# One explicit order for linear attention and the quantised network, with the last tile's norm in its first turn

**Profiler page.** How to read it: one execution, slowest core, us unless ns; L and a number is a source line. 1 busy time by engine, 2 the same in 40 slices (tenths; PEclk the granted TensorE clock), 3 DMA queues, 4 the chain that set the end, 5 groups by cost and what they waited for, 6 DMA issues and landing times. The chain is left out here.

```text
span 926.4 us, 26347 instructions
## 1 busy us (share of the span) xinstructions
PE 780.6 (84%) x10674; PEld 444.1 (48%) x10674; DVE 704.0 (76%) x1336; ACT 457.5 (49%) x796; POOL 231.4 (25%) x194
## 2 busy tenths in 40 slices
PE   7398999989887846889997988989999688768986
PEld 3276766766666612333443433333343266435552
DVE  4455546889999869999978776788888545659994
ACT  5355666666565514656786861211111235457762
POOL 6560101001000120000006574333333100007661
PEclk9689999999998967999998988999999889889997
DMA  7200000000000002656676668787888100000000
GB/s 244 96 4 4 5 4 5 5 4 5 4 5 4 4 0 92 238 237 251 269 243 250 250 249 312 255 269 253 260 277 280 55 2 1 0 1 9 26 24 34
DMA packets 33890, 104.89 MB, mean 113 GB/s; under 512 B 4400, under 2 KB 6256, under 8 KB 33264
## 3 DMA queue, kind: packets, MB, share of 16 engines
q1 hardware_dynamic: 33200, 102.28, 31.0%
q10 hardware_dynamic: 576, 0.99, 0.3%
HBM read 53.98 MB, written 48.23 MB: 110 GB/s over the span
## 5 line engine op out<-in xcount | busy, mean ns | idle before, releaser
L1291 PE MATMUL bank<-RS,Wd 128*128 128x512 f32 x256 | 134.1, 613 | 9.4 <-DVE RS L1354 9.3
L1354 DVE TENSOR_TENSOR RS<-so_ug,bank 128x512 f32<-128x512 f32 x128 | 84.2, 673 | 25.1 <-PE bank L1277 12.8
L958 ACT ACTIVATE att_qk<-bank 128x512 f32<-128x512 f32 x128 | 66.7, 602 | 57.4 <-PE bank L728 57.4
L1256 POOL TENSOR_TENSOR so_ug<-so_ug 128x512 f32<-128x512 f32 x48 | 63.6, 1326 | 110.7 <-DMA so_ug<-hidden 110.7
L1291 PEld LDWEIGHTS bank<-RS,Wd 128*128 128x128 f32 x256 | 48.1, 195 | 60.5 <-issue 29.7
L1597 POOL TENSOR_TENSOR so_made<-so_ug 128x512 f32<-128x512 f32 x23 | 35.6, 1563 | 159.9 <-DVE bank L1800 149.3
L1621 ACT ACTIVATE so_ug<-bank,bu 128x512 f32<-128x512 f32 x80 | 54.7, 683 | 18.2 <-PE bank L57 18.1
L55 PE MATMUL bank<-Hhi,Wgh 128*128 128x512 f16 x128 | 50.0, 391 | 8.5 <-DVE so_made L1752 8.4
L1052 DVE TENSOR_TENSOR att_am<-bank,causal 128x512 f32<-128x512 f32 x32 | 22.0, 688 | 43.1 <-PE bank L765 43.0
L460 DVE TENSOR_TENSOR att_sorting<-att_sorting 128x256 f32<-128x256 f32 x103 | 49.8, 484 | 0.0
L55 PE MATMUL bank<-Hhi,Wuh 128*128 128x512 f16 x128 | 49.8, 389 | 0.0
(11 more groups left out here) (415 smaller groups left out, 1900.1 us busy)
## 6 DMA issues: line engine op xcount, KB each, us to landing
so_ug<-hidden SPq DMA_DIRECT2D x48, 768.0 KB, 4.8
hidden<-so_off SPq DMA_DIRECT2D x48, 512.0 KB, 3.0
hidden<-so_made SPq DMA_DIRECT2D x80, 256.0 KB, 2.0
so_ug<-hidden SPq DMA_DIRECT2D x16, 512.0 KB, 4.4
XT<-in_L_attn_x_dram SPq DMA_DIRECT2D x8, 256.0 KB, 7.0
out_dram<-ff_xo SPq DMA_DIRECT2D x8, 256.0 KB, 2.0
keys<-in_L_ffn_Wup_dram SPq DMA_DIRECT2D x1, 1024.0 KB, 4.9
F<-in_L_ffn_Wgate_dram SPq DMA_DIRECT2D x1, 1024.0 KB, 7.2
```

The lines of the kernel that those rows point to most:

```text
L958: nc.scalar.activation(qk[t % 2][:, r, :, :].rearrange("p a l -> p (a l)"), psF[r], ACT.Relu).then_inc(s_["fe"], 1)
L1256: nc.gpsimd.tensor_tensor(u, u, g, ALU.mult).then_inc(s_pp, 1)
L1291: nc.tensor.matmul(psY[j][:, :], Wd[:, n, :], hh[n % 4][:], start=False, stop=n == EBLK - 1).then_inc(s_dn[n % 4], 1)
L1354: nc.vector.tensor_tensor(hh[i][:], pg[four % 2][:, i if four % 2 else i // 2 * 3 + i % 2, :], psW[k % 4][:, :], ALU.mult).then_inc(s_hh[k ...
```

**Timings so far.**

| what | us |
|---|---|
| median of 3 executions | 925.78 (923.56 to 929.38) |
| profiled execution, its own time | 928.15 |
| its span | 926.4 |
| busy in the span: PE, DVE, ACT, POOL | 780.6, 704.0, 457.5, 231.4 |
| granted TensorE clock, mean of the span; window 730 to 740 | 0.934; 0.64 |
| the last tile's norm on PE: centre at 731.24, variance at 733.05 | 1.12, 2.08 |
| the last tile's norm on ACT: square, Ln, Exp, Hhi | 0.60, 0.69, 0.63, 0.81 |
| the last tile's norm on DVE: product, scale and shift, Hlo | 0.69, 0.55, 0.69 |
| first product of the last layer on PE starts | 741.80 |
| sums of the last batch copied by DVE, start | 793.11 |

**Reference program.**

```python
h = layernorm(x) * (1 + ca) + sa                 # of the 4 batches
q, k, v = split(h @ W_qkv.T)
q, k = relu(q) + 1e-6, relu(k) + 1e-6
kv = einsum('bnd,bne->bde', k, v)
z = 1 / (einsum('bnd,bd->bn', q, k.sum(1)) + 1e-6)
x = x + ga * (einsum('bnd,bde,bn->bne', q, kv, z) @ W_out.T + b_out)
h = layernorm(x) * (1 + cb) + sb
g, u = fp4(h) @ fp4(w_gate).T, fp4(h) @ fp4(w_up).T    # 128 -> 352, blocks of 16 share a scale
x = x + gb * (fp4(silu(g) * u) @ fp4(w_down).T)        # 352 -> 128
```

**Change tried.** The norm of tile 7 leaves the expert stage and is done by new functions (last_centre to last_low) in the first turn of the last layer, into the same Hhi and Hlo, with scratch buffers and banks that are idle there; waits are added where these are used next. The loops over turns are replaced by one written-out list on each of the four engines. These lists hold the same operations as before, in another order: centre and variance of a batch come earlier or later, the first tiles' fp4 of x are taken among the last batches, and GpSimd's two steps of a quantisation can be apart. The table load at the start of the last layer's ACT list is left out.

```diff
 
                 tiles(pe, tile)
-                centre(NT - 1)
-                variance(NT - 1)
...
                 tiles(act, tile)
-                normal(NT - 1, NB - 1)
 
             def on_dve(dve):
...
                                                    XT[:, cols], ALU.mult, ALU.add).then_inc(s_x, 1)
 
                 tiles(dve, tile)
-                normalise(NT - 1, NB - 1)
-                h_low(NT - 1)
...
@@ -1889,6 +1884,8 @@
                 sq, rs, xn = (tb(n, [P, ST]) for n in ("sq", "rs", "xn"))
                 names = ("one", "kv", "k", "v", "acc", "q", "qd", "kvd", "kT", "kTd", "M", "Md", "nd", "dn", "rd", "at",
                          "t", "ot", "x", "cen", "sq", "var", "ln", "rs", "xn", "h")
+                names += ("last_cen", "last_sq", "last_var", "last_ln", "last_rs", "last_xn", "last_h", "last_hi", "last_lo")
...
                         def keys_values(g):
                             upto(pe, "k", g - 1)
+                            if g == 4 * NB - 2:
+                                upto(pe, "last_hi", 1)
+                                upto(pe, "last_lo", 1)
...
 
                         def back(t):
+                            if t == 0:
+                                upto(pe, "last_ln", 1)
                             upto(pe, "at", t + 1)
...
+                        def last_centre():
+                            nc.tensor.matmul(psC, centre_w[:], XT[:, last], start=True,
+                                             stop=True).then_inc(s_["last_cen"], 1)
+
+                        def last_variance():
+                            upto(pe, "last_sq", 1)
+                            nc.tensor.matmul(psT, mean_w[:], sq[:], start=True, stop=True).then_inc(s_["last_var"], 1)
 
...
+                            if t == 0 and c == 0:
+                                upto(pe, "at", NT)
+                            if t == 0 and c == 1:
+                                upto(pe, "ln", NT)
                             till(pe, s_e2, t + 1)
                             till(pe, s_m, t * CH + c - 1)
...
-                        def last_turns():
-
...
+                        keys_values(0)
+                        keys_values(1)
+                        last_centre()
+                        keys_values(2)
+                        accumulate(0)
+                        accumulate(1)
+                        keys_values(3)
+                        accumulate(2)
+                        last_variance()
+                        accumulate(3)
+                        queries(0)
+                        turned(0)
+                        keys_values(4)
+                        projected(0)
+                        queries(1)
+                        keys_values(5)
+                        products(0)
+                        keys_values(6)
+                        queries(2)
+                        accumulate(4)
+                        back(0)
+                        keys_values(7)
+                        products(1)
+                        queries(3)
+                        centre(0)
+                        accumulate(5)
+                        accumulate(6)
+                        variance(0)
+                        accumulate(7)
+                        back(1)
...
+                        back(5)
+                        centre(4)
+                        turned(3)
+                        by_token(0)
+                        projected(3)
+                        variance(4)
+                        products(6)
+                        by_token(1)
+                        products(7)
+                        centre(5)
+                        back(6)
+                        variance(5)
+                        quantised_back(0)
+                        back(7)
+                        gate_up(0, 0)
+                        centre(6)
+                        variance(6)
+                        centre(7)
+                        by_token(2)
+                        variance(7)
+                        quantised_back(1)
+                        gate_up(0, 1)
+                        gate_up(0, 2)
+                        gate_up(0, 3)
+                        gate_up(1, 0)
...
                         def gated(t):
+                            if t == 0:
+                                upto(act, "last_lo", 1)
                             upto(act, "t", t + 1)
...
+                        def last_square():
+                            upto(act, "last_cen", 1)
+                            nc.scalar.activation(sq[:], psC, ACT.Square).then_inc(s_["last_sq"], 1)
+
+                        def last_root():
+                            upto(act, "last_var", 1)
+                            nc.scalar.activation(rs[:], psT, ACT.Ln, bias=eps_ln[:]).then_inc(s_["last_ln"], 1)
+                            upto(act, "last_ln", 1)
+                            nc.scalar.activation(rs[:], rs[:], ACT.Exp, scale=-0.5).then_inc(s_["last_rs"], 1)
+
+                        def last_high():
+                            upto(act, "last_xn", 1)
+                            nc.scalar.activation(Hhi[:, last], xn[:], ACT.Identity, bias=mod[:, 1, 0, NB - 1:NB],
+                                                 scale=mod[:, 1, 1, NB - 1:NB]).then_inc(s_["last_hi"], 1)
 
...
                         upto(act, "one", 4)
-                        order(turn)
-                        last_turns()
-                        for t in range(NT + 1):
-                            network_turn(t)
+                        values(0)
+                        values(1)
+                        last_square()
+                        values(2)
+                        values(3)
+                        last_root()
+                        turned(0)
+                        values(4)
+                        last_high()
+                        values(5)
+                        values(6)
+                        gated(0)
+                        values(7)
+                        square(0)
+                        inverse_root(0)
+                        gated(1)
+                        turned(1)
+                        values(8)
+                        modulated(0)
...
                         def normalise(t):
+                            if t == 0:
+                                upto(dve, "last_hi", 1)
                             upto(dve, "rs", t + 1)
...
+                        def last_normalise():
+                            upto(dve, "last_rs", 1)
+                            nc.vector.tensor_tensor(xn[:], psC, rs[:], ALU.mult).then_inc(s_["last_xn"], 1)
+
+                        def last_full():
+                            upto(dve, "last_xn", 1)
+                            nc.vector.tensor_scalar(ot[0][:], xn[:], mod[:, 1, 1, NB - 1:NB], mod[:, 1, 0, NB - 1:NB],
+                                                    ALU.mult, ALU.add).then_inc(s_["last_h"], 1)
+
+                        def last_low():
+                            upto(dve, "last_h", 1)
+                            upto(dve, "last_hi", 1)
+                            nc.vector.tensor_tensor(Hlo[:, last], ot[0][:], Hhi[:, last],
+                                                    ALU.subtract).then_inc(s_["last_lo"], 1)
 
...
-                        last_turns()
-                        for t in range(NT + 2):
-                            network_turn(t)
+                        keys(0)
+                        keys(1)
+                        keys(2)
+                        keys(3)
+                        summed(0)
+                        queries(0)
+                        last_normalise()
+                        projected(0)
+                        last_full()
+                        queries(1)
+                        keys(4)
+                        last_low()
+                        divide(0)
+                        keys(5)
+                        keys(6)
+                        queries(2)
+                        add_x(0)
+                        keys(7)
+                        divide(1)
+                        queries(3)
+                        summed(1)
...
+                        normalise_x(1)
+                        add_x(7)
+                        quantise_x(1)
+                        normalise(6)
+                        normalise_x(2)
+                        gated(0, 0)
+                        normalise(7)
+                        round_x(2)
+                        gated(0, 1)
+                        gated(0, 2)
+                        gated(0, 3)
+                        hidden_scales(0)
+                        normalise_hidden(0)
+                        gated(1, 0)
+                        gated(1, 1)
+                        normalise_x(3)
+                        round_hidden(0)
```

More of the change, by code:

```diff
@@ new lines, in _ @@
+                        centre(1)
+                        products(2)
+                        variance(1)
+                        accumulate(8)
+                        accumulate(9)
```

(140 more changed lines are left out.)

476 lines of the change are left out of this document (230 added, 246 removed).

**Outcome.** Faster: a run takes 2.5% less time than it did.

| | before | after |
|---|---|---|
| median of the executions, us | 924.67 (922.41 to 929.38, 4) | 905.52 (902.19 to 909.11, 4) |
| profiled execution, its time and span | 928.15, 926.4 | 903.46, 901.8 |
| granted TensorE clock, mean of the span | 0.934 | 0.951 |

The ratio on record is 0.9754, with a 95% interval of 0.9717 to 0.9791: 2.5% faster, or 22.8 us of the 925.78 before. The prediction said 911.5, with 903 to 919. By the ratio, 925.78 us become 903.0, at the very edge of the range. The direction held, and the gain was 1.6 times the 14.3 us forecast by the ratio, 1.3 times by the medians.

A forecast was written before the change was run, and what follows sets the result against it. Attention was taken as a chain hopping through PE, ACT and DVE with queueing, PE 89% busy. Terms -5 -4.5 -3 -3 = -15.5 gave about 910.5 us from 925.8, taken as 911.5; range 903 to 919.

The forecast's parts named there:

- Attention: Last layer's batches, 15.7 us each: better interleaving of the PE, ACT, DVE chain saves 1.5 us in three periods, -4.5.
- The norm of the last tile: Tile 7's norm, 7.7 us alone before the last layer, moves into the first turn, charged 3 us: about -5.
- The opening: Start of the network: normalise_x(2) and rounding of x no longer delay first hidden scales, -3; earlier take_h and x tiles, -3.
- 3 for the rest: From last batch's sums to first hidden scales, 35 us: part goes as take_h and x tiles are ready earlier, -3.
- The network and its tail: First to last hidden scales, 73.5 us with DVE nearly never idle, and the 21.5 us one-tile tail: both unchanged.
- The other side: Attention's four batches: tighter in-order lists stall on late waits, losing 4 us each with a lower TensorE clock: 927 us.

**Why the prediction was wrong in size.**

The prediction had the right mechanisms and undervalued two of its terms, attention above all. The main cause of the gain is that the new order lets TensorE run without gaps through linear attention: from the first batch's sums to the last batch's it took 43.1 us before and 34.7 after. Beside it stand the earlier start, since the last tile's norm no longer runs alone, and a shorter way into the network. Of the 22.8 us, by ratios of kernels that take the change in steps: 3.1 came from the norm's move alone, well placed in the old order, 9.4 from the new order of the four batches, 9.9 from the order of the network's opening, and 0.4, which is nothing, from the order of the network itself. Each step is uncertain by 3 to 6 us, and the steps lean on each other: the norm's move is worth 3.1 us in the old order and 7.3 in the new one, and the opening's step holds 1.7 us of the last attention period.

**Attention: 1.5 us for each of three periods, 4.5 in all.** This was the failing step: "PE is too busy for much more". It read 89% busy as 89% used. In the kernel before, a group of products that stands alone takes 1.13 to 1.17 us until its result is out; packed behind others the same group advances the engine by 0.86 to 0.92. Extra query products of 1.3 us per batch did not lengthen the old periods of 15.7 us at all. After the change a batch took 11.6 us on the mean, with TensorE busy throughout. From sums to sums the three periods went from 11.8, 15.7 and 15.7 us to 11.5, 12.7 and 10.5: the two long ones gave 3.0 and 5.2, where 1.5 each had been forecast, and all three 8.4 for 4.5. After the change the same extra products, 5.2 us in all, cost 4.7 us over the three periods, so TensorE's slack is gone. It is not alone: one extra query copy per tile on VectorE, 4.8 us in all, cost 3.3 us there.

**The norm of the last tile: 5 us were forecast,** 7.7 us of work that ran alone, less a charge of 3 for the same work inside the first turn (4.7, rounded up). The charge was wrong for the new order. With the norm put back behind the expert loop, and all else as changed, the kernel was 7.3 us slower, and its way from the first product to the last batch's sums was only 0.6 us shorter (1.3 against a kernel with as low a clock in the first turn), so the work cost about 1 us there and not 3. In the old order the same work cost that way 5.0 us with the norm's VectorE part ahead of the first batch's sum copy (and nothing was gained, ratio 1.0006), and 3.7 behind it, where 3.1 us were gained. So the 3 us were near the truth for the old order, and the term belongs to the list and not to the norm. Why the new order takes the work in so cheaply, though TensorE is full there, was not tried.

**The opening: 3 us for the fp4 scales of x tile 2, which stood ahead of the first hidden scales, and 3 for the rest.** The first was right where it was claimed: with the step of tile 2 put back behind the gates of tile 0, the first hidden scales came 2.6 us later. But that kernel lost 5.7 us in its last layer, since two more microseconds went in the next tiles, beside a lower granted clock, and one in the tail. For the second, the way from the last sums to the first hidden scales with tile 2 late was 4.8 us shorter than in the profile of before (30.3 for 35.1). A part of that is clock: in a kernel with the old order there and a granted clock of 0.95, where before had 0.81, the way took 31.9, which leaves 1.6 us at like clocks. So the opening's 6 us were about right, 4 to 5 at like clocks. The reason given, that the x tiles are ready earlier, is not the whole of it: the last norm of attention came 4.5 us sooner behind the last sums (16.7 us for 21.2, or for 20.3 at the higher clock), with centre and variance of the last batches earlier in the lists.

**The network and its tail: nothing.** Right, as far as one profile of each can tell. First to last hidden scales took 73.5 us before and 73.3 after, VectorE nearly without a gap in both, and the old order of the network's turns under the new opening took the same time as the whole change. The tail, 21.5 us to the end of the last output instruction, is 24.6 to the end of the span before and 23.4 after; other kernels of either order have 23.1 to 24.8.

**The other side**, that a tighter list stalls where one wait comes late, did not come about in the change as made. It is real, though: the norm alone in a badly chosen place left TensorE idle for 2.98 us behind a VectorE instruction that waited for a root, and the move gained nothing.

The sum itself is 0.2 us off: 925.8 less 15.5 is 910.3. That the time came out at the edge of the range owes something to errors of one sign, too small a gain in attention and too large a charge for the norm.

Open is the clock's exact share of the opening's 9.9 us. From the last sums to the first hidden scales the mean granted clock was 0.81 before and 0.94 after, and the kernels with the old order there lie 3.2 us apart between 0.81 and 0.95. Two more things were not tried: ScalarE was never loaded with extra work, and the table load at the start of its list was not left out by itself; before, it ran from 741.5 to 742.8, ahead of ScalarE's first copy at 743.65, which waited for TensorE.

**What to carry to other kernels.**

When an engine looks 90% busy in a stage that hops between engines, compare the length of one of its groups alone with the distance at which the same groups follow each other, and dose it: add a little work to it. If the period does not change, the engine does not bind, and reordering can win the difference. Dose the other engines too: after a good reordering two paths can be nearly the same length, and each dose shows. With in-order lists, moved work costs by what stands behind it in the list, so put its waits after whatever frees the busiest engine. Take the gain of an earlier start together with what it does to the stretch behind it, and compare stretches at like granted clocks.

**What the runs showed of the hardware.**

- The same fp32 product of 512 columns stands in the chain of waits with 1.14 us alone, and with 0.86 to 0.92 behind others, at the full granted clock. The fp16 products of 128x512 have 0.38 us each and start 0.21 to 0.22 us apart, as the timeline of the changed kernel shows:

```profile
742.50 0.38 PE L55 MATMUL bank<-Hhi,W1h 128*128 128x512 f16 x1
...
742.71 0.38 PE L56 MATMUL bank<-Hhi,W1l 128*128 128x512 f16 x1
...
742.93 0.38 PE L57 MATMUL bank<-Hlo,W1h 128*128 128x512 f16 x1
```

  The Trainium skill has both in formulas for bf16, on its page TensorE: Matmul & The Clock Gate, in Single matmul latency and Back-to-back issue gap: at 512 columns and the full clock they give 379 ns and 216 ns. The trace agrees. The second of these sections also names about 131 ns a product as the sustained spacing at 512 columns; in the last layer of both kernels no two of these products start less than 0.21 us apart. An estimate from the periods: some 4 us of each 15.7 in the old attention stage (15.7 less the 11.6 after) were such latency or gaps, 2.1 of them gaps (PE was busy 13.5 of 15.7).
- The granted clock of TensorE fell to 0.68 between 800 and 805 us of the changed kernel, after a stretch in which PE was busy 6.7 of 10 us. With two filler products there it fell ten microseconds later, to 0.84 and 0.81, and nothing was won; a kernel with the same list there and no filler also kept 1.00 until 820. In the kernel before it was 0.51 from 820 to 825, about the lower of its two levels (1.2 GHz), and a pair of gate products took 1.38 us there for 0.76 at the full clock.
- The stretch from first to last hidden scales followed the granted clock of its first 20 us. It took 73.3 to 73.9 us in the five kernels with 0.91 or more, and 74.2 to 75.4 in eight of the nine with 0.82 to 0.86 (73.4 in the other). A gain of 4.2 us ahead of it, from cheaper variance products, was followed by 75.4 us for 73.3 at a clock of 0.83, so half of it was given back.
- The same instructions ahead of the last layer took between 729.3 and 736.7 us in fourteen profiled executions, which is more than most single steps of this change.
